# The last half-layer of a decoder in two parts of two token tiles

## The chip, the cores and the metric

The kernel runs on one core of one Trainium2 chip. Its time is the device time of one execution, in microseconds (us), from the first to the last work of the program; several executions are timed and their median is given.

## What is computed

Four decoder blocks run one after the other on `x` of shape 2 x 512 x 128 (batch, tokens, channels), with a context of 32 tokens of 96 channels. Each block has causal or full self-attention, cross-attention on the context, and a feed-forward part, each behind a layer norm. The last block, and within it the last batch, is where the change lies. Cut to what matters of it:

```python
h = _layer_norm(x, n1_w, n1_b)
x = _attention(h, h, q1_w, k1_w, v1_w, o1_w, o1_b) + x
h = _layer_norm(x, n2_w, n2_b)
x = _attention(h, context, q2_w, k2_w, v2_w, o2_w, o2_b) + x
h = _layer_norm(x, n3_w, n3_b)
proj = h @ ff1_w + ff1_b
a, gate = jnp.split(proj, 2, axis=-1)
h = a * jax.nn.gelu(gate, approximate=False)
x = h @ ff2_w + ff2_b + x
```

## The kernel before

One batch has 512 tokens in four tiles of 128 tokens (`TB = 4`). `x` lies in SBUF with the 128 tokens of a tile on the partitions. The three later blocks are worked off as six half-layers, one for each block and batch. A half-layer's self-attention fills TensorE (PE); the cross-attention and feed-forward part of one half-layer is spread out beside the self-attention of the next. The last half-layer (`LAST`) has no next one. So its cross-attention and feed-forward part stand alone at the end of the program, in a function `last_tail` that each engine has. No scheduler is at work there: each engine does its instructions in the order of the code, and semaphores tie the engines to each other.

The steps of the tail, all on four token tiles at once:

- The self-attention's output lies in PSUM bank F0. VectorE (DVE) adds it to `x` (L1239) and takes the statistics of the norm (L1004, then L1009).
- GpSimd (POOL) makes the reciprocal root of the variance with a power (L452 to L457, the power is L455), and later adds a bias row to `x` (L462).
- ScalarE (ACT) normalises the four tiles, one instruction each, into `xhat` (L668). PE transposes them into bank F1 (L1435). ACT applies the norm's weight and bias on the way to `hT` (L677).
- PE makes the cross-attention scores of the four tiles, banks S0 to S0+3 (L1809). DVE takes maxima, differences, sums and reciprocals for one tile after the other (L1250 to L1263), ACT the exponentials (L848), POOL the division (L566).
- PE transposes the probabilities of each tile (L1817), ACT copies them out (L852), and PE multiplies them with the folded value and output weights (L1826), all four tiles into bank F0.
- The same norm again: L1239, L1004, L1009, L452 to L457, L668, L1435, L677.
- Feed-forward: four gate matmuls (L1840) and four value matmuls (L1846) of 512 tokens each, Gelu on ACT (L866), the product on DVE (L1280), and 16 matmuls back to 128 channels (L1861) into bank F0.
- DVE adds these to `x` (L1239), and SyncE (SP) stores the batch with one transfer (L425).

`idle_ones(bank, count)` (L1429) issues matmuls on ones whose result nobody reads. PE runs 22 of them ahead of each of the two norms' transposes, while the other engines do the norm.

The waits that matter for the steps are these few lines:

```python
# PE, ahead of the transposes and of the scores or gates
pe.wait_ge(ln_xhat, nth_ln)
pe.wait_ge(ln_hT, ln_nth(h, CROSS))
# DVE, ahead of the second and of the last sum: all four tiles
dve.wait_ge(co_ready, nth(h, TB, TB - 1))
dve.wait_ge(fo_ready, nth(h))
# SP, ahead of the store of a batch
sp.wait_ge(ff_added, LOOP_LAYERS * B + b + 1)
```

Of the kernel before, what the change touches and what calls it, by code (L numbers as in the profile page):

```python
# [13 lines left out]
HID = 512  # L14
# [53 lines left out]
def decoder_stack_kernel(nc, x_in, ctx_t, tgt_mask, enc_mask, consts, w0_qk, w0, wk0, vec0, rows0,  # L68
# [13 lines left out]
    with ctx:  # L82
# [226 lines left out]

        def cols_of(b):  # L310
            return slice(b * T, (b + 1) * T)
# [35 lines left out]
        def _(sp):  # L347
# [75 lines left out]
            for b in range(B):  # L423
                sp.wait_ge(ff_added, LOOP_LAYERS * B + b + 1)
                sp.dma_start(out_dram[:, rows_of(b), :], x[:, rows_of(b), :]).then_inc(stored, 16)  # L425
            sp.wait_ge(stored, 16 * B)
# [3 lines left out]
        def _(pool):  # L430
# [18 lines left out]

            def rstd_of(nth_ln, b):  # L450
                pool.wait_ge(ln_var, nth_ln)
                steps.add(pool.tensor_tensor(veps[:, rows_of(b)], mv[:, rows_of(b), 1], eps[:, rows_of(b)], ALU.add))  # L452
                steps.add(pool.tensor_tensor(less[:, rows_of(b)], mv[:, rows_of(b), 0], minus[:, rows_of(b)], ALU.mult))
                steps.wait()
                steps.add(pool.tensor_tensor(rstd[:, rows_of(b)], veps[:, rows_of(b)], mhalf[:, rows_of(b)], ALU.pow))  # L455
                steps.wait()
                pool.tensor_tensor(shift[:, rows_of(b)], less[:, rows_of(b)], rstd[:, rows_of(b)], ALU.mult)\  # L457
                    .then_inc(ln_rstd, 1)
# [100 lines left out]
            def last_tail():  # L559
                h, b = LAST, batch_of(LAST)  # L560
                rstd_of(ln_nth(h, CROSS), b)
                bias_of(ln_nth(h, CROSS), b, cross_bias_row(h))
# [5 lines left out]
                rstd_of(ln_nth(h, FF), b)  # L568
                bias_of(ln_nth(h, FF), b, ff_bias_row(h))
# [87 lines left out]
        def _(act):  # L657
# [182 lines left out]
            def last_tail():  # L840
                h, l, b = LAST, layer_of(LAST), batch_of(LAST)
                v = vl[:, l % 2, :]
                normalise_rows(ln_nth(h, CROSS), b)
                finish_turn(ln_nth(h, CROSS), b, F1, v[:, 2:3], v[:, 3:4])
# [14 lines left out]
                exp(3)  # L859
                for t in range(1, TB):  # L860
                    turned(t)
                normalise_rows(ln_nth(h, FF), b)
                finish_turn(ln_nth(h, FF), b, F1, v[:, 4:5], v[:, 5:6])
# [134 lines left out]
        def _(dve):  # L998
            steps = Steps(dve, dve_step)

            def ln_stats(b, x_ready, x_nth):
                dve.wait_ge(x_ready, x_nth)
                for n in range(b * TB, (b + 1) * TB):
                    ins = dve.bn_stats(stats[:, n, :], x[:, n, :])  # L1004
                steps.add(ins)
                steps.wait()
                dve.memset(dve_pad[:, :], 0.0)
                for n in range(b * TB, (b + 1) * TB):
                    ins = dve.bn_aggr(mv[:, n, :], stats[:, n, :])  # L1009
                ins.then_inc(ln_var, 1)  # L1010
# [224 lines left out]
            def last_tail():  # L1235
                h, l, b = LAST, layer_of(LAST), batch_of(LAST)

                def add_rows():
                    return dve.tensor_tensor(x[:, rows_of(b), :], ps[:, F0, :].rearrange("p (t c) -> p t c", c=C),  # L1239
                                             x[:, rows_of(b), :], ALU.add)  # L1240

                dve.wait_ge(op_ready, nth(h))
                dve.wait_ge(bias_added, bias_nth(h - B, ATTN))
                add_rows().then_inc(o_done, 1)
                ln_stats(b, o_done, nth(h))

# [26 lines left out]
                dve.wait_ge(co_ready, nth(h, TB, TB - 1))  # L1273
                dve.wait_ge(bias_added, bias_nth(h, CROSS))
                add_rows().then_inc(c_added, 1)
                ln_stats(b, c_added, nth(h))
# [6 lines left out]
                dve.wait_ge(fo_ready, nth(h))  # L1283
                dve.wait_ge(bias_added, bias_nth(h, FF))
                add_rows().then_inc(ff_added, 1)
# [139 lines left out]
        def _(pe):  # L1425
# [377 lines left out]
            def last_tail():  # L1803
                h, l, b = LAST, layer_of(LAST), batch_of(LAST)
                idle_ones(S0, 22)
                turn_rows(ln_nth(h, CROSS), b, F1)
                pe.wait_ge(ln_hT, ln_nth(h, CROSS))
                for t in range(TB):
                    pe.matmul(ps[:, S0 + t, :], hT[:, tokens_of(b, t)], Gm[:, b, :], start=True, stop=True)\  # L1809
                      .then_inc(c_ready, 1)  # L1810
# [10 lines left out]
                def outs(t):  # L1821
                    pe.wait_ge(ct_done, nth(h, TB, t))
                    if t == 0:
                        pe.wait_ge(o_done, nth(h))
                    for j in range(4):
                        mm = pe.matmul(ps[:, F0, t * C:(t + 1) * C], P2_last[:, t, j, :], Um[:, b, j, :],  # L1826
# [8 lines left out]
                idle_ones(S0, 22)  # L1835
                turn_rows(ln_nth(h, FF), b, F1)
                pe.wait_ge(ln_hT, ln_nth(h, FF))

                def gate(j):
                    pe.matmul(ps[:, S0 + j, :], w_p[:, HID + j * 128:HID + (j + 1) * 128], hT[:, cols_of(b)],  # L1840
                              start=True, stop=True).then_inc(f_ready, 1)

                def value(j):
                    if LAST_VALUE_BANK[j] == S0:
                        pe.wait_ge(f_gelu, nth(h, FC, 0))
                    pe.matmul(ps[:, LAST_VALUE_BANK[j], :], w_p[:, j * 128:(j + 1) * 128], hT[:, cols_of(b)],  # L1846
                              start=True, stop=True).then_inc(f_ready, 1)

                gate(0)
                gate(1)  # L1850
                value(0)
                gate(2)
                value(1)
# [386 lines left out]
```

## Time and profile before

| | us |
|---|---|
| runs before: median of 3 | 1037.31 |
| lowest, highest | 1036.73, 1041.96 |
| the profiled execution, its own time | 1041.56 |
| its span, first to last instruction | 1039.8 |
| PE busy in the span | 987.6 |
| DVE, ACT, POOL busy in the span | 643.9, 582.1, 613.2 |

The span is that of one execution, taken by the profiler; its own time is 1.8 us longer than the span. It lies near the highest of the three runs. A busy PE is one on which a matmul is under way, at either of its clock levels. The tail, from the sum at 995.75 us to the end, is 44 us of the span.

### The profile page before, as it was taken

To read this page: it belongs to the slowest core of one execution; us is meant where nothing else is said; L and a number is where in the kernel's file an instruction comes from. 1 tells how busy PE (TensorE), PEld (TensorE's weight loads), DVE (VectorE), ACT (ScalarE), POOL (GpSimd) and SP (SyncE) were. 2 spreads that over 40 slices of the span, in tenths; PEclk is the share of its full clock that TensorE was granted. 3 is DMA by queue.
4 is the path that set the end of the run, shared out by engine and by line. 5 is a ranking of instruction groups with operands and counts; after the bars stand their busy time and mean duration, and the time that the engine had idled before them with its cause. 6 is when DMAs were issued, how large, how long until landed. Compare 5 with 4: busy or idle time off the path is not lost.

```text
span 1039.8 us, 17482 instructions
## 1 busy us (share of the span) xinstructions
PE 987.6 (95%) x6771; PEld 580.9 (56%) x6771; DVE 643.9 (62%) x1306; ACT 582.1 (56%) x878; POOL 613.2 (59%) x522
## 2 busy tenths in 40 slices
PE   8899898899999999999999999999999999999978
PEld 5555545545466655556545665554655566555546
DVE  4866661467656585666766558577586655856352
ACT  3465635355766456654576645766457664665422
POOL 5224232166676577695767666769576666675621
PEclk9999999989999999999999999999999999999999
DMA  3240101000022000011001200000000000000000
GB/s 92 71 117 17 54 13 42 0 2 1 1 72 72 1 1 2 1 42 41 1 1 40 72 1 1 1 1 1 2 1 1 32 1 2 2 1 11 1 1 11
DMA packets 14082, 21.42 MB, mean 21 GB/s; under 512 B 1840, under 2 KB 11664, under 8 KB 13328
## 3 DMA queue, kind: packets, MB, share of 16 engines
q1 hardware_dynamic: 12848, 19.77, 6.3%
q8 instruction: 55, 0.90, 0.4%
q10 hardware_dynamic: 1056, 0.52, 0.2%
q14 instruction: 27, 0.22, 0.1%
q0 software_dynamic: 96, 0.00, 0.0%
HBM read 17.67 MB, written 0.52 MB: 17 GB/s over the span
## 4 chain that ended last, share of the span: by engine, by line
PE 68%; DVE 18%; ACT 6%; issue 3%; POOL 3%; DMA 1%; SPq 0%; POOLq 0%; ACTq 0%; DVEq 0%
PE ps L1978 12%; PE ps L1961 11%; DVE mcol L1300 4%; PE ps L1937 4%; PE ps L1633 4%; PE ps L1894 3%; PE ps L1923 3%; PE ps L1769 2%; PE ps L1732 2%; PE ps L1501 2%; PE ps L1489 2%; PE ps L1736 2%; PE ps L1464 2%; PE ps L1997 2%; ACT xhat L668 2%
## 5 line engine op out<-in xcount | busy, mean ns | idle before, releaser
L1300 DVE TENSOR_REDUCE mcol<-ps 128x2 f32<-128x1024 f32 x192 | 232.7, 1212 | 137.1 <-PE ps L1937 135.9
L922 ACT ACTIVATE room<-ps 128x1024 f32<-128x1024 f32 x192 | 196.6, 1024 | 204.5 <-PE ps L1961 106.2
L585 POOL TENSOR_TENSOR Psum<-Psum,room 128x1024 f32<-128x1024 f32 x94 | 223.4, 2376 | 29.7 <-ACT room L922 26.5
L1978 PE MATMUL ps<-room,V 128*32 128x512 f32 x1536 | 193.3, 598 | 0.0
L581 POOL TENSOR_TENSOR Psum<-room 128x1024 f32<-128x1024 f32 x48 | 114.0, 2375 | 131.9 <-PE ps L1997 103.7
L1961 PE MATMUL ps<-QK,KD 64*128 64x512 f32 x576 | 101.0, 428 | 4.0 <-ACT room L922 3.8
L1961 PE MATMUL ps<-QK 64*128 64x512 f32 x576 | 103.5, 409 | 0.0
L1937 PE MATMUL ps<-QK 64*128 64x512 f32 x384 | 83.6, 429 | 6.9 <-DVE mcol L1300 6.6
L1978 PEld LDWEIGHTS ps<-room,V 128*32 128x32 f32 x1536 | 40.2, 109 | 70.0 <-issue 61.1
L1961 PEld LDWEIGHTS ps<-QK 64*128 64x128 f32 x576 | 50.8, 185 | 38.5 <-issue 29.4
L707 ACT ACTIVATE room<-ps 128x1024 f32<-128x1024 f32 (+2 forms) x48 | 42.4, 883 | 52.5 <-PE ps L1489 52.4
L1961 PEld LDWEIGHTS ps<-QK,KD 64*128 64x128 f32 x576 | 46.8, 185 | 35.3 <-issue 15.9
L1937 PEld LDWEIGHTS ps<-QK 64*128 64x128 f32 x384 | 36.5, 184 | 52.3 <-issue 26.4
L599 POOL TENSOR_TENSOR room<-O_l,spread 128x512 f32<-128x512 f32 x47 | 60.0, 1277 | 5.4 <-issue 4.6
L668 ACT ACTIVATE xhat<-x,shift,rstd 128x128 f32<-128x128 f32 x96 | 39.5, 482 | 40.0 <-POOL shift L457 40.0
L476 POOL TENSOR_TENSOR pool_pad<-mhalf 128x1 f32<-128x1 f32 x32 | 6.2, 195 | 82.9 <-ACT room L707 82.7
L1304 DVE TENSOR_TENSOR QM<-ps,sel 68x512 fp32r<-68x512 f32 x48 | 33.0, 687 | 34.7 <-PE ps L1943 34.7
L1923 PEld LDWEIGHTS ps<-room,hT 128*128 128x128 f32 x384 | 51.4, 195 | 4.8 <-issue 0.4
L928 ACT ACTIVATE O_l<-ps 128x512 f32<-128x512 f32 x48 | 28.6, 597 | 43.5 <-PE ps L1978 43.4
L1923 PE MATMUL ps<-room,hT 128*128 128x128 f32 x384 | 51.7, 278 | 0.0
L591 POOL TENSOR_TENSOR QK<-K_step,KD 128x384 fp32r<-128x384 f32 x48 | 48.6, 1013 | 5.1 <-ACT KD L907 5.1
L452 POOL TENSOR_TENSOR veps<-mv,eps 128x4 f32<-128x4 f32 x24 | 4.9, 203 | 78.2 <-DVE mv L1009 78.2
(244 smaller groups left out, 1928.5 us busy)
## 6 DMA issues: line engine op xcount, KB each, us to landing
wraw<-in_w_attn SPq DMA_DIRECT2D x3, 1024.0 KB, 5.9
wx<-in_w_cross SPq DMA_DIRECT2D x3, 1024.0 KB, 7.8
room<-in_w_attn SPq DMA_DIRECT2D x3, 1024.0 KB, 5.7
wc<-in_w_ctx SPq DMA_DIRECT2D x3, 768.0 KB, 5.9
wf<-in_w_ff SPq DMA_DIRECT2D x3, 768.0 KB, 5.7
QK<-hTl SPq DMA_DIRECT2D x32, 64.0 KB, 2.0
wqk<-in_w_qk SPq DMA_DIRECT2D x8, 129.0 KB, 2.3
wf<-in_w SPq DMA_DIRECT2D x1, 768.0 KB, 7.1
```

What stands on the lines that cost most here:

```text
L581: pool.tensor_tensor(Psum[:, :, :], Pt[:, c % 2, 0, :, :], Pt[:, c % 2, 1, :, :], ALU.add)\
L585: ins = pool.tensor_tensor(Psum[:, :, :], Psum[:, :, :], Pt[:, c % 2, s, :, :], ALU.add)
L591: pool.tensor_tensor(QK[:, c % RING, KLO, 128:T], K_step[:, c % 2, :], KD[:, c % 2, :].bitcast(f32), ALU.subtract).then_inc(kd_lo, 1)
L599: pool.tensor_tensor(On[:, c % PAIRS, :], Osb, spread[:, :], ALU.mult).then_inc(o_norm, 1)
L668: ins = act.activation(xhat[:, n % TB, :], x[:, n, :], ACT.Identity, bias=shift[:, n:n + 1], scale=rstd[:, n:n + 1])
L707: act.activation(dst, src, ACT.Exp, scale=SCALE0).then_inc(s0_exp, 1)
L922: act.activation(Pt[:, c % 2, s, :, :], ps[:, S0:S0 + 2, :], ACT.Exp, scale=SCALE).then_inc(s_exp, 1)
L1300: dve.tensor_reduce(mcol[:, :, t], ps[:, M0:M0 + 2, :], X, ALU.max, negate=True).then_inc(d_max, 1)
L1923: mm = pe.matmul(ps[:, O_BANK, t * C:(t + 1) * C], hT[:, tokens_of(b, t)], of_v(l, i), start=True, stop=True)
L1937: mm = pe.matmul(ps[:, M0 + e, :], q[own, QHI, t * 128:(t + 1) * 128], q[own, KHI, :], start=True, stop=True)
L1961: mm = pe.matmul(ps[:, S0 + e, :], k_part[own, :], q[own, q_part, :], start=n + s == 0, stop=n == 2 and s > 0, skip_group_check=True)
L1978: mm = pe.matmul(ps[own, O_BANK, :], V[:, c % 2, s, own], Pt[:, c % 2, s, j // 2, :], start=s == 0, stop=s == TB - 1)
```

## The change

The two norms of the tail, the scores, the attention's outputs, the gate and value matmuls and the store are done in two parts, each of two token tiles: tiles 0 and 1, then tiles 2 and 3. Sum, statistics, power, normalisation, transposes and `hT` each run once for each part. The outputs of the attention go to two banks (`OUT_BANK`: F0 and S0), so do the last matmuls (`DOWN_BANK`: F0 and S0+1), and the transposes use a bank of their own for the second part (`turn_bank`). The gate and value matmuls become 16 of 256 tokens instead of 8 of 512. The matmuls on ones become 14 and 12 instead of 22 and 22. ACT calls Gelu once on a pad right behind the last exponential. The batch is stored with two transfers. The first sum of the tail stays whole.

In the diff below, the lines left out are the body of `rstd_rows` and `stats_of` (the old bodies with a slice of rows as argument), and the calls that use them for whole batches elsewhere.

```diff
+        def half_rows(k):
+            return slice(batch_of(LAST) * TB + 2 * k, batch_of(LAST) * TB + 2 * k + 2)
+
+        def half_cols(k):
+            return slice(half_rows(k).start * 128, half_rows(k).stop * 128)
+
+        def turn_bank(part, k):
+            return F1 if k == 0 else X_BANK if part == CROSS else O_BANK
+
+        OUT_BANK, DOWN_BANK = (F0, S0), (F0, S0 + 1)
+
+        def half_ln(part, k):
+            return ln_nth(LAST, CROSS) + 2 * (part == FF) + k
...
-            for b in range(B):
-                sp.wait_ge(ff_added, LOOP_LAYERS * B + b + 1)
-                sp.dma_start(out_dram[:, rows_of(b), :], x[:, rows_of(b), :]).then_inc(stored, 16)
-            sp.wait_ge(stored, 16 * B)
+            for n, done in enumerate((rows_of(0), half_rows(0), half_rows(1))):
+                sp.wait_ge(ff_added, nth(LAST - 1) + n)
+                sp.dma_start(out_dram[:, done, :], x[:, done, :]).then_inc(stored, 16)
+            sp.wait_ge(stored, 16 * 3)
...
+            def rstd_rows(nth_ln, done):
...
-                rstd_of(ln_nth(h, CROSS), b)
-                bias_of(ln_nth(h, CROSS), b, cross_bias_row(h))
+                rstd_rows(half_ln(CROSS, 0), half_rows(0))
+                rstd_rows(half_ln(CROSS, 1), half_rows(1))
+                bias_of(half_ln(CROSS, 1), b, cross_bias_row(h))
...
-                normalise_rows(ln_nth(h, CROSS), b)
-                finish_turn(ln_nth(h, CROSS), b, F1, v[:, 2:3], v[:, 3:4])
+
+                def normalise_half(part, k):
+                    act.wait_ge(ln_rstd, half_ln(part, k))
+                    act.wait_ge(ln_turned, max(half_ln(CROSS, 0) - 1, half_ln(part, k) - 2))
+                    for n in range(half_rows(k).start, half_rows(k).stop):
+                        ins = act.activation(xhat[:, n % TB, :], x[:, n, :], ACT.Identity, bias=shift[:, n:n + 1],
+                                             scale=rstd[:, n:n + 1])
+                    ins.then_inc(ln_xhat, 1)
+
+                def finish_half(part, k, scale, bias):
+                    act.wait_ge(ln_turned, half_ln(part, k))
+                    act.activation(hT[:, half_cols(k)], ps[:, turn_bank(part, k), 256 * k:256 * k + 256], ACT.Identity, bias=bias,
+                                   scale=scale).then_inc(ln_hT, 1)
+
+                normalise_half(CROSS, 0)
+                finish_half(CROSS, 0, v[:, 2:3], v[:, 3:4])
+                normalise_half(CROSS, 1)
+                finish_half(CROSS, 1, v[:, 2:3], v[:, 3:4])
...
                 exp(2)
                 turned(0)
                 exp(3)
+                act.activation(act_pad[:, :], mhalf[:, 0:1], ACT.Gelu)
                 for t in range(1, TB):
                     turned(t)
-                normalise_rows(ln_nth(h, FF), b)
-                finish_turn(ln_nth(h, FF), b, F1, v[:, 4:5], v[:, 5:6])
+                normalise_half(FF, 0)
+                finish_half(FF, 0, v[:, 4:5], v[:, 5:6])
+                normalise_half(FF, 1)
+                finish_half(FF, 1, v[:, 4:5], v[:, 5:6])
...
+                def add_half(k, bank):
+                    done = half_rows(k)
+                    return dve.tensor_tensor(x[:, done, :],
+                                             ps[:, bank, 256 * k:256 * k + 256].rearrange("p (t c) -> p t c", c=C),
+                                             x[:, done, :], ALU.add)
+
+                dve.wait_ge(bias_added, bias_nth(h - B, ATTN))
                 dve.wait_ge(op_ready, nth(h))
-                dve.wait_ge(bias_added, bias_nth(h - B, ATTN))
-                add_rows().then_inc(o_done, 1)
-                ln_stats(b, o_done, nth(h))
+                dve.tensor_tensor(x[:, rows_of(b), :], ps[:, F0, :].rearrange("p (t c) -> p t c", c=C),
+                                  x[:, rows_of(b), :], ALU.add).then_inc(o_done, 1)
+                for k in range(2):
+                    stats_of(half_rows(k), o_done, nth(h))
...
-                dve.wait_ge(co_ready, nth(h, TB, TB - 1))
                 dve.wait_ge(bias_added, bias_nth(h, CROSS))
-                add_rows().then_inc(c_added, 1)
-                ln_stats(b, c_added, nth(h))
+                for k in range(2):
+                    dve.wait_ge(co_ready, nth(h, TB, 2 * k + 1))
+                    add_half(k, OUT_BANK[k]).then_inc(c_added, 1)
+                    stats_of(half_rows(k), c_added, nth(h) + k)
...
-                dve.wait_ge(fo_ready, nth(h))
                 dve.wait_ge(bias_added, bias_nth(h, FF))
-                add_rows().then_inc(ff_added, 1)
+                for k in range(2):
+                    dve.wait_ge(fo_ready, nth(h) + k)
+                    add_half(k, DOWN_BANK[k]).then_inc(ff_added, 1)
...
-                idle_ones(S0, 22)
-                turn_rows(ln_nth(h, CROSS), b, F1)
-                pe.wait_ge(ln_hT, ln_nth(h, CROSS))
-                for t in range(TB):
-                    pe.matmul(ps[:, S0 + t, :], hT[:, tokens_of(b, t)], Gm[:, b, :], start=True, stop=True)\
-                      .then_inc(c_ready, 1)
+
+                def turn_half(part, k):
+                    pe.wait_ge(ln_xhat, half_ln(part, k))
+                    for t in (2 * k, 2 * k + 1):
+                        mm = pe.transpose(ps[:, turn_bank(part, k), t * 128:(t + 1) * 128], xhat[:, t, :], ident)
+                    mm.then_inc(ln_turned, 1)
+
+                idle_ones(S0, 14)
+                for k in range(2):
+                    turn_half(CROSS, k)
+                    pe.wait_ge(ln_hT, half_ln(CROSS, k))
+                    for t in (2 * k, 2 * k + 1):
+                        pe.matmul(ps[:, S0 + t, :], hT[:, tokens_of(b, t)], Gm[:, b, :], start=True, stop=True)\
+                          .then_inc(c_ready, 1)
 
                 def turn(t):
                     pe.wait_ge(c_norm, nth(h, TB, t))
...
                     pe.wait_ge(ct_done, nth(h, TB, t))
                     if t == 0:
                         pe.wait_ge(o_done, nth(h))
+                    if t == 2:
+                        pe.wait_ge(c_sub, nth(h, TB, 0))
                     for j in range(4):
-                        mm = pe.matmul(ps[:, F0, t * C:(t + 1) * C], P2_last[:, t, j, :], Um[:, b, j, :],
+                        mm = pe.matmul(ps[:, OUT_BANK[t // 2], t * C:(t + 1) * C], P2_last[:, t, j, :], Um[:, b, j, :],
                                        start=j == 0, stop=j == 3)
                     mm.then_inc(co_ready, 1)
 
...
                     turn(t)
                     outs(t - 1)
                 outs(TB - 1)
-                idle_ones(S0, 22)
-                turn_rows(ln_nth(h, FF), b, F1)
-                pe.wait_ge(ln_hT, ln_nth(h, FF))
-
-                def gate(j):
-                    pe.matmul(ps[:, S0 + j, :], w_p[:, HID + j * 128:HID + (j + 1) * 128], hT[:, cols_of(b)],
-                              start=True, stop=True).then_inc(f_ready, 1)
-
-                def value(j):
-                    if LAST_VALUE_BANK[j] == S0:
-                        pe.wait_ge(f_gelu, nth(h, FC, 0))
-                    pe.matmul(ps[:, LAST_VALUE_BANK[j], :], w_p[:, j * 128:(j + 1) * 128], hT[:, cols_of(b)],
-                              start=True, stop=True).then_inc(f_ready, 1)
-
-                gate(0)
-                gate(1)
-                value(0)
-                gate(2)
-                value(1)
-                gate(3)
-                value(2)
-                value(3)
-                pe.wait_ge(c_added, nth(h))
+
+                def gate(j, k):
+                    return pe.matmul(ps[:, S0 + j, 256 * k:256 * k + 256], w_p[:, HID + j * 128:HID + (j + 1) * 128],
+                                     hT[:, half_cols(k)], start=True, stop=True)
+
+                def value(j, k):
+                    return pe.matmul(ps[:, LAST_VALUE_BANK[j], 256 * k:256 * k + 256], w_p[:, j * 128:(j + 1) * 128],
+                                     hT[:, half_cols(k)], start=True, stop=True)
+
+                idle_ones(M0 + 1, 12)
+                turn_half(FF, 0)
+                pe.wait_ge(ln_hT, half_ln(FF, 0))
+                pe.wait_ge(c_added, nth(h) + 1)
+                for j in range(FC):
+                    gate(j, 0)
+                turn_half(FF, 1)
+                value(0, 0)
+                pe.wait_ge(ln_hT, half_ln(FF, 1))
+                gate(0, 1).then_inc(f_ready, 1)
+                gate(1, 1).then_inc(f_ready, 1)
+                value(0, 1).then_inc(f_ready, 1)
+                gate(2, 1).then_inc(f_ready, 1)
+                value(1, 0)
+                value(1, 1).then_inc(f_ready, 1)
+                gate(3, 1).then_inc(f_ready, 1)
+                value(2, 0)
+                value(2, 1).then_inc(f_ready, 1)
+                pe.wait_ge(f_gelu, nth(h, FC, 0))
+                value(3, 0)
+                value(3, 1).then_inc(f_ready, 1)
                 for j in range(FC):
                     pe.wait_ge(f_u, FC * h + j + 1)
+                    if j == 0:
+                        pe.wait_ge(f_gelu, nth(h, FC, 1))
                     for t in range(TB):
-                        mm = pe.matmul(ps[:, F0, t * C:(t + 1) * C], U4[:, j, t * 128:(t + 1) * 128], w_2[:, j, :],
-                                       start=j == 0 and t == 0, stop=j == FC - 1, skip_group_check=True)
-                mm.then_inc(fo_ready, 1)
+                        mm = pe.matmul(ps[:, DOWN_BANK[t // 2], t * C:(t + 1) * C], U4[:, j, t * 128:(t + 1) * 128], w_2[:, j, :],
+                                       start=j == 0 and t % 2 == 0, stop=j == FC - 1, skip_group_check=True)
+                        if j == FC - 1 and t % 2 == 1:
+                            mm.then_inc(fo_ready, 1)
```

On PE, the place between the last self-attention matmul and the first transpose of probabilities stood so before (L1429: matmuls on ones, L1435: transposes of `xhat`, L1809: scores, L1817: transposes of probabilities):

```order
L1429 MATMUL ps<-ones_r 128x512 x22
L1435 MATMUL ps<-cst,xhat 128x128 [waits ln_xhat]
L1435 MATMUL ps<-cst,xhat 128x128 x3
L1809 MATMUL ps<-Gm,hT 128x512 [waits ln_hT]
L1809 MATMUL ps<-Gm,hT 128x512 x3
L1817 MATMUL ps<-cst,late 128x128 [waits c_norm]
```

and stands so now (L1476, L1856, L1864, L1872 are the same four):

```order
L1476 MATMUL ps<-ones_r 128x512 x14
L1856 MATMUL ps<-cst,xhat 128x128 [waits ln_xhat]
L1856 MATMUL ps<-cst,xhat 128x128
L1864 MATMUL ps<-Gm,hT 128x512 [waits ln_hT]
L1864 MATMUL ps<-Gm,hT 128x512
L1856 MATMUL ps<-cst,xhat 128x128 [waits ln_xhat]
L1856 MATMUL ps<-cst,xhat 128x128
L1864 MATMUL ps<-Gm,hT 128x512 [waits ln_hT]
L1864 MATMUL ps<-Gm,hT 128x512
L1872 MATMUL ps<-cst,late 128x128 [waits c_norm]
```

The scores of the first part now wait for two transposed tiles, and the transposes of the second part stand behind them.

On PE, the feed-forward part began so before (L1840: gates, L1846: values):

```order
L1429 MATMUL ps<-ones_r 128x512 x22
L1435 MATMUL ps<-cst,xhat 128x128 [waits ln_xhat]
L1435 MATMUL ps<-cst,xhat 128x128 x3
L1840 MATMUL ps<-hT,wf 128x512 [waits ln_hT]
L1840 MATMUL ps<-hT,wf 128x512
L1846 MATMUL ps<-hT,wf 128x512
L1840 MATMUL ps<-hT,wf 128x512
L1846 MATMUL ps<-hT,wf 128x512
L1840 MATMUL ps<-hT,wf 128x512
L1846 MATMUL ps<-hT,wf 128x512
```

and begins so now (L1476 ones, L1856 transposes, L1894 gates, L1898 values):

```order
L1476 MATMUL ps<-ones_r 128x512 x12
L1856 MATMUL ps<-cst,xhat 128x128 [waits ln_xhat]
L1856 MATMUL ps<-cst,xhat 128x128
L1894 MATMUL ps<-hT,wf 128x256 [waits c_added,ln_hT]
L1894 MATMUL ps<-hT,wf 128x256 x3
L1856 MATMUL ps<-cst,xhat 128x128 [waits ln_xhat]
L1856 MATMUL ps<-cst,xhat 128x128
L1898 MATMUL ps<-hT,wf 128x256
L1894 MATMUL ps<-hT,wf 128x256 [waits ln_hT]
L1894 MATMUL ps<-hT,wf 128x256
L1898 MATMUL ps<-hT,wf 128x256
L1894 MATMUL ps<-hT,wf 128x256
```

All four gates of the first part stand ahead of the second part's transposes, one value matmul behind them, and then a wait for the second part of `hT`.

On ACT, the end of the attention and the second norm stood so before (L848 exponentials, L852 copies of transposed probabilities, L668 and L677 the norm, L866 Gelu):

```order
L848 ACTIVATE late<-late 128x512 [waits c_sub]
L852 ACTIVATE room<-ps 128x512 [waits ct_ready] x3
L668 ACTIVATE xhat<-x,shift,rstd 128x128 [waits ln_turned,ln_rstd]
L668 ACTIVATE xhat<-x,shift,rstd 128x128 x3
L677 ACTIVATE hT<-ps,vl 128x512 [waits ln_turned]
L866 ACT_TABLE_LOAD
L866 ACTIVATE room<-ps,vl 128x512 [waits f_ready] x4
```

and stands so now (L883, L887, L867, L873, L904; L895 is the Gelu on the pad):

```order
L883 ACTIVATE late<-late 128x512 [waits c_sub]
L895 ACT_TABLE_LOAD
L895 ACTIVATE act_pad<-mhalf 128x1
L887 ACTIVATE room<-ps 128x512 [waits ct_ready] x3
L867 ACTIVATE xhat<-x,shift,rstd 128x128 [waits ln_turned,ln_rstd]
L867 ACTIVATE xhat<-x,shift,rstd 128x128
L873 ACTIVATE hT<-ps,vl 128x256 [waits ln_turned]
L867 ACTIVATE xhat<-x,shift,rstd 128x128 [waits ln_turned,ln_rstd]
L867 ACTIVATE xhat<-x,shift,rstd 128x128
L873 ACTIVATE hT<-ps,vl 128x256 [waits ln_turned]
L904 ACTIVATE room<-ps,vl 128x512 [waits f_ready] x4
```

The load of the Gelu table has moved from behind the second norm to between the last exponential and the copy of tile 1. The normalisation of the second part stands behind `hT` of the first.

## Rows read from the trace of the kernel before

**Rows 1.** The page: busy us of each engine, share of the span, instructions

```profile
PE 987.6 (95%) x6771; PEld 580.9 (56%) x6771; DVE 643.9 (62%) x1306; ACT 582.1 (56%) x878; POOL 613.2 (59%) x522
```

**Rows 2.** Chain that ended last, first norm (start us, us, what)

```profile
995.75 0.70 DVE x L1239
996.48 0.87 DVE stats L1004 x4
...
997.49 0.29 DVE mv L1009 x3
...
998.28 1.03 POOL rstd L455
...
999.62 1.66 ACT xhat L668 x4
...
1001.32 0.67 PE ps L1435 x4
...
1002.01 0.79 ACT hT L677
...
1002.84 1.14 PE ps L1809 x2
```

**Rows 3.** The same chain, from the attention's outputs to the last sum

```profile
1012.08 1.71 PE ps L1826 x8
...
1016.70 1.86 PE ps L1826 x16
...
1018.58 0.70 DVE x L1239
...
1025.67 1.98 PE ps L1840 x4
...
1032.80 3.58 PE ps L1861 x32
...
1036.41 0.69 DVE x L1239
```

**Rows 4.** Stretches: sum; PE, PEld, DVE, ACT, POOL busy; clock; DMA share, GB/s

```profile
1006.54:1008.80 2.26, 0.00 (x0) 0.00 (x0) 2.19 (x5) 0.63 (x1) 1.05 (x1) 1.00 0.00 0
1008.80:1010.96 2.16, 0.76 (x4) 0.42 (x5) 2.09 (x5) 1.23 (x2) 1.05 (x1) 0.60 0.00 0
1010.96:1016.00 5.04, 5.04 (x24) 5.04 (x25) 1.73 (x5) 1.82 (x3) 2.06 (x2) 0.50 0.00 0
```

**Rows 5.** The same view: last of five stretches at clock 0.50, and their sum

```profile
1009.22:1016.04 6.82, 5.43 (x27) 5.09 (x26) 3.40 (x8) 2.76 (x5) 3.10 (x3) 0.50 0.00 0
sum 20.47, PE 19.08 PEld 14.56 DVE 7.95 ACT 8.62 POOL 9.40; mean PE 3.82 PEld 2.91 DVE 1.59 ACT 1.72 POOL 1.88
```

**Rows 6.** Timeline: matmuls on ones, table load, first Gelu, the store

```profile
1018.30 5.26 PE L1429 MATMUL ps<-ones_r 128*128 128x512 f32 x22
...
1025.63 1.28 ACT L866 ACT_TABLE_LOAD   x1
...
1026.93 1.45 ACT L866 ACTIVATE room<-ps,vl 128x512 f32<-128x512 f32 x2
...
1037.13 0.38 SPq L425 DMA_DIRECT2D out<-x  x1
```

**Rows 7.** Groups by form, whole span (busy us, mean ns of one, idle before)

```profile
L1289 DVE TENSOR_TENSOR QK<-ps,QK 128x128 fp32r<-128x128 f32 x48 | 13.9, 290 | 44.1 <-ACT QK L903 43.6
...
L1004 DVE BATCH_NORM_STATS2 stats<-x 128x6 f32<-128x128 f32 x96 | 20.9, 281 | 2.6 <-DMA v<-in_vec 1.8
...
L668 ACT ACTIVATE xhat<-x,shift,rstd 128x128 f32<-128x128 f32 x96 | 39.5, 482 | 40.0 <-POOL shift L457 40.0
...
L718 ACT ACTIVATE K2T<-ps,v 128x64 f32<-128x64 f32 x1 | 0.3, 315 | 1.1 <-PE ps L1529 1.1
...
L457 POOL TENSOR_TENSOR shift<-less,rstd 128x4 f32<-128x4 f32 x24 | 4.9, 206 | 1.9
```

**Rows 8.** The page's DMA issues (KB each, us to landing)

```profile
QK<-hTl SPq DMA_DIRECT2D x32, 64.0 KB, 2.0
```

More of the change, by code:

```diff
@@ L448, in _ @@
             pool.memset(Vpad[:, 0:TB, :, :], 0.0).then_inc(zeroed_v, 1)
-            def rstd_of(nth_ln, b):
[L451 to L458, printed above, removed]
+            def rstd_rows(nth_ln, done):
+                pool.wait_ge(ln_var, nth_ln)
+                steps.add(pool.tensor_tensor(veps[:, done], mv[:, done, 1], eps[:, done], ALU.add))
+                steps.add(pool.tensor_tensor(less[:, done], mv[:, done, 0], minus[:, done], ALU.mult))
+                steps.wait()
+                steps.add(pool.tensor_tensor(rstd[:, done], veps[:, done], mhalf[:, done], ALU.pow))
+                steps.wait()
+                pool.tensor_tensor(shift[:, done], less[:, done], rstd[:, done], ALU.mult)\
+                    .then_inc(ln_rstd, 1)
+            def rstd_of(nth_ln, b):
+                rstd_rows(nth_ln, rows_of(b))
             def bias_of(nth_ln, b, row):
@@ L567, in last_tail @@
                                        ALU.mult).then_inc(c_norm, 1)
-                rstd_of(ln_nth(h, FF), b)
-                bias_of(ln_nth(h, FF), b, ff_bias_row(h))
+                rstd_rows(half_ln(FF, 0), half_rows(0))
+                rstd_rows(half_ln(FF, 1), half_rows(1))
+                bias_of(half_ln(FF, 1), b, ff_bias_row(h))
             def zero_blocks(l):
@@ L1001, in ln_stats, with stats_of @@
             def ln_stats(b, x_ready, x_nth):
+                stats_of(rows_of(b), x_ready, x_nth)
+            def stats_of(done, x_ready, x_nth):
                 dve.wait_ge(x_ready, x_nth)
-                for n in range(b * TB, (b + 1) * TB):
+                for n in range(done.start, done.stop):
                     ins = dve.bn_stats(stats[:, n, :], x[:, n, :])
@@ L1007, in ln_stats @@
                 dve.memset(dve_pad[:, :], 0.0)
-                for n in range(b * TB, (b + 1) * TB):
+                for n in range(done.start, done.stop):
                     ins = dve.bn_aggr(mv[:, n, :], stats[:, n, :])
@@ L1236, in last_tail @@
                 h, l, b = LAST, layer_of(LAST), batch_of(LAST)
-                def add_rows():
-                    return dve.tensor_tensor(x[:, rows_of(b), :], ps[:, F0, :].rearrange("p (t c) -> p t c", c=C),
-                                             x[:, rows_of(b), :], ALU.add)
+                def add_half(k, bank):
[4 more added lines that the diff above has]
+                dve.wait_ge(bias_added, bias_nth(h - B, ATTN))
                 dve.wait_ge(op_ready, nth(h))
-                dve.wait_ge(bias_added, bias_nth(h - B, ATTN))
-                add_rows().then_inc(o_done, 1)
-                ln_stats(b, o_done, nth(h))
+                dve.tensor_tensor(x[:, rows_of(b), :], ps[:, F0, :].rearrange("p (t c) -> p t c", c=C),
+                                  x[:, rows_of(b), :], ALU.add).then_inc(o_done, 1)
+                for k in range(2):
+                    stats_of(half_rows(k), o_done, nth(h))
                 def centre(t):
```

## The prediction

> **What bounds the kernel now.** I read the page first. PE has a matmul under way for 987.6 us of the span, 95% [rows 1], so almost nowhere does another engine set the time. The tail is the exception, and the change lies there alone. So I read the chain that ended last through the two norms and the feed-forward part [rows 2, 3], then the busy time and the granted clock in stretches of the tail [rows 4, 5], then single instructions in the timeline [rows 6].
>
> The chain shows a norm as a line of steps on four engines, each waiting for all four tiles of the one before. From the end of the sum (996.45 us) to the first score (1002.84) it takes 6.39 us [rows 2]. The second time, the last output matmul ends at 1018.56 and the first gate starts at 1025.67: 7.11 us, the sum included [rows 3]. Behind each norm stands full work: DVE is busy for 2.19 of 2.26 us and 2.09 of 2.16 us behind the scores [rows 4], and PE runs gates, values and last matmuls without a gap from 1025.67 to the sum at 1036.41 [rows 3]. So a norm that ends earlier moves everything behind it. PE's clock was at its lower level, 0.50 (1.2 GHz), from 1009.22 to 1016.04, after PE had been idle for 2.26 us and busy for only 0.76 of the next 2.16 [rows 4, 5]; output matmuls took 1.71 us a tile there and 0.93 (1.86 for two) at the upper level [rows 3].
>
> **First norm.** It now ends for the scores with tiles 0 and 1. What each step of two tiles saves against four:
> - Statistics: four took 0.87, one alone 0.28 [rows 2, 7], so a step costs 0.20 and two fall away: 0.39. The second statistic saves two of the three steps in 0.29 [rows 2]: 0.19.
> - The power on POOL: 1.03 for 4 columns [rows 2], and no row has it for 2. Another POOL operation of the same 4 columns takes 0.206 [rows 7]. If the rest goes with the columns, two cost 0.61 and 0.41 is saved; if it is fixed, nothing is. I take 0.41, since the same size costs five times as much with a power as without one, which looks like work for each element. The lower end stays at 0.
> - Normalisation: four in 1.66, one 0.48 [rows 2, 7], so 0.39 a step: two save 0.79.
> - Transposes: 0.67 for four, one step 0.11: 0.22 saved.
> - `hT`: 0.79 for 512 columns [rows 2], 0.315 for 64 [rows 7], so about 0.27 less for 256.
>
> Together 2.27 us, 1.86 with a fixed power. The first score starts near 1000.6. The second part must not hold DVE up later: PE finishes two scores at 0.86 each by 1002.3, transposes tiles 2 and 3, ACT needs 0.52, and the third score is there at about 1004.5. DVE wants it 3.5 us after the first maximum, near 1005.3. So the cover is 0.8 us. POOL's second chain and its bias (1.3 us) end before 1003, over 2 us before the first division. The 14 matmuls on ones end before 999, ahead of the transposes at 999.5.
>
> **Attention.** DVE's chain moves as a whole by 2.27 us. The table load now stands on ACT ahead of the copy of tile 1's probabilities; queued behind it are the copies of tiles 1 to 3, for which PE waits. It costs 1.28, the first Gelu followed it by 0.02 us [rows 6], and the pad's Gelu adds about 0.2: the copy comes at most 1.5 us later. Between the transposes of tile 1 and the outputs that need this copy PE has the outputs of tile 0 and the transposes of tile 2: 1.71 + 0.85 us at the lower clock, 0.93 + 0.44 at the upper, and the copy itself takes 0.6 of them only where it isn't covered by waiting for POOL. So 0 to 0.25 shows, and I take 0.1. The Trainium skill (ScalarE: Activation LUTs, What ACT_TABLE_LOAD costs) gives a drain of about 1.38 us beside a load of 1.28. By that the copy would come up to 2.9 us later, and the sum would be 0.3 to 1.5 less; the Gelu 0.02 us behind the load in this trace speaks against it.
>
> **Second norm.** Call E the end of the last output matmul (1018.56 before). The first part needs only tiles 0 and 1, whose outputs end about 2.3 us before E. Its sum costs 0.42 (0.69 for 512 columns, 0.29 for 128 [rows 3, 7]), and the steps above add some 3.1: ready at E+1.2, with a fixed power E+1.6. But PE first runs its matmuls on ones. 22 took 5.26 [rows 6], so 12 take 2.8 from E-0.26, and the transposes start at E+2.6. This row decides, not the norm. Transposes 0.45, `hT` 0.52: the gates start at E+3.6 instead of E+7.1.
>
> Then the second part comes between. Four half gates of 0.43 (0.86 is a whole one) last to E+5.3; the second `xhat` is ready at about E+4.5, so the transposes follow at once, and `hT` ends at E+6.3. PE covers this with one value matmul to E+6.0 and waits 0.3. Eleven half matmuls (4.73), 3.58 for the last ones [rows 3] and 0.27 of latency end at E+14.9. Before it was E+17.85. That is 2.95 us. Gelu and product have room: the last product ends near E+12.1 and is wanted at E+14.0. The added waits on `c_sub`, `c_added` and the first two Gelus have been met by then.
>
> **End.** The last sum falls from 0.69 to 0.42: 0.28. From 1037.13 the store took 2.67 to the span's end, 0.38 of it the issue [rows 6]. It is now two transfers. The first is issued 0.4 us earlier, so the second doesn't queue behind its issue. A transfer of 64 KB lands in 2.0 us [rows 8], the old one of 256 KB in 2.3; so the gain lies between 0 and 0.3 and I take 0.2.
>
> **Sum.** 2.27 - 0.1 + 2.95 + 0.28 + 0.2 = 5.6 us. Against the profiled execution, 1041.56 (span 1039.8 and 1.76 around it), that is 1036.0. That execution lies 4.25 above the median of the runs, 1037.31, and the runs themselves spread to 1041.96. Five stretches at the lower clock, 20.47 us with PE busy for 19.08 [rows 5], cost up to half of that, so a run with fewer of them explains such a spread; four of the five lie before the tail and stay. I count from the median: 1037.31 - 5.6 = 1031.7. If the shorter idle stretch of PE in the attention spares it the lower level, some 1.9 more can be won (four tiles at 0.78 are 3.1, less what PE then waits for POOL's divisions, estimated at 1.2); and the lowest run lies 0.6 below the median. The low end is 1029.2.
>
> **Rivals.**
> 1. *The pieces bring less.* The power is fixed (-0.4), the table shows 0.25, the store brings nothing (-0.2), or PE waits for the second `hT` longer than 0.3. The sum is then 4.2 to 4.9: 1032.4 to 1033.1. For it speaks that no row has the power for two columns. Chance 0.22.
> 2. *The gain is there, but the median falls on executions like the profiled one.* 1036.0 to 1036.4. One of three runs and the profiled one were of that kind. Chance 0.16.
> 3. *Fewer matmuls on ones let the clock fall.* If the upper level were lost behind the outputs, each us of PE work there would take two. About 12.6 us of such work stand between E and the last sum, so over all of it the end would move to 1044.3. The gain is gone from 5.6 us of work on, and it is slower by over 0.5% from 10.8. Stretches as long as those of before, 3.4 to 6.8 us, cost 1.7 to 3.4: 1033.4 to 1035.1. Against it: the lower level came after PE had been idle [rows 4], and the new gaps here are below 0.7 us. The Trainium skill (TensorE: Matmul & The Clock Gate, Part 1) calls the throttled level the default that activity releases, which speaks for this rival. Nearly all of the work at the lower level: 0.04; a short stretch: 0.05.
> 4. *The feed-forward part gets another bound:* a product on DVE or a Gelu late by over 1.9 us, the room above. 1033 to 1035. Chance 0.03.
>
> **How the numbers follow.** 0.50 is left for the forecast. A measurement here can tell about 0.5%, 5.2 us, so the limit is 1032.1, only 0.4 above it. Faster: the forecast and 0.02 of rival 1's upper edge, 0.52. Slower: 0.04. Same: the rest, 0.44. The range runs from 1029.2 to the 1036.3 of rival 2. The forecast's own range is 1029.2 to 1032.2.
>
> **What would show it.** In the profile after: the first score some 2.3 us earlier against the first sum; two power rows of 0.6 us each (1.0 refutes it); the transposes of the second norm behind the 12th matmul on ones, not behind `xhat`; one wait of about 0.3 us on PE for the second `hT`; about 14.9 us from the last output to the last sum. A clock below 1.00 behind the outputs, or a table load that holds ACT for over 1.5 us, would make it wrong.

## The result, and the profile after

Over 14 runs each the median is 1034.37 us (1030.06 to 1036.88) against 1040.49 (1036.12 to 1043.51) before. The ratio is 0.994, with a 95% interval of 0.9922 to 0.9958. The forecast of 1031.7 was counted from the 1037.31 of the first three runs; the 14 place the kernel before 3.2 us higher. The difference of the medians is 6.1 us, and 5.6 was forecast.

Runs of one kernel spread over 7 us, and the granted clock goes with it: the changed kernel's run of 1030.06 had a mean clock of 0.998, that of 1036.83 one of 0.988. So the pieces below are read from the tail of the traces, from the start of its first sum to the end of the span: 44.08 us before, 37.93 after.

The chain that ended last, in the changed kernel, through the first norm (start us, us, what), answers to [rows 2]:

```profile
995.04 0.70 DVE x L1287
...
995.77 0.49 DVE stats L1045 x2
...
996.40 0.16 DVE mv L1050
...
997.05 0.72 POOL rstd L469
...
998.07 0.89 ACT xhat L867 x2
...
999.00 0.45 PE ps L1856 x2
...
999.47 0.57 ACT hT L873
...
1000.09 1.14 PE ps L1864 x2
```

The steps of the norm are shorter, and none has gone; the sum, which stays whole, and the first score take what they took. From the start of the sum to the first score it is now 5.04 us instead of 7.09.

The same chain from the attention's outputs (L1883) to the last sum, which answers to [rows 3]:

```profile
1009.21 1.71 PE ps L1883 x8
...
1011.77 0.95 PE ps L1883 x8
...
1013.16 1.84 PE ps L1883 x16
1015.01 2.77 PE ps L1476 x12
1017.77 0.23 PE ps L1856 x2
...
1018.03 0.57 ACT hT L873
...
1018.65 1.99 PE ps L1894 x8
1020.64 0.23 PE ps L1856 x2
...
1020.90 0.57 ACT hT L873
...
1021.52 1.13 PE ps L1894 x4
...
1026.53 3.14 PE ps L1927 x28
...
1029.70 0.02 DVEq L1331
...
1029.76 0.80 DVE x L1281 x2
```

Before, the second norm was a line of DVE, POOL and ACT steps. Now the matmuls on ones (L1476) stand in the chain in their place, and the gates start 3.64 us behind the last output (at 1015.00) instead of 7.1. Behind the first part's gates the second part's transposes and `hT` are on the chain too. DVEq is an entry of DVE's queue.

Stretches of the changed kernel at the lower clock (low stretches below; columns as in [rows 4]): the first one of the program, the one in the attention, and the sum of all four up to there:

```profile
45.80:52.63 6.83, 6.83 (x31) 6.12 (x31) 4.99 (x13) 2.14 (x4) 4.09 (x9) 0.50 0.09 24
...
1008.36:1011.78 3.42, 3.42 (x18) 3.42 (x17) 1.57 (x4) 2.57 (x4) 2.06 (x2) 0.50 0.00 0
sum 17.08, PE 17.08 PEld 14.57 DVE 8.32 ACT 7.64 POOL 9.67; mean PE 4.27 PEld 3.64 DVE 2.08 ACT 1.91 POOL 2.42
```

Before, the attention's stretch was 6.82 us long and PE waited for 1.39 of it [rows 5]. Now PE works through all of it, and the upper level is back after half the time. That the one follows from the other isn't shown: the stretch at 45.80 lasted 6.83 us with PE busy throughout.

The gain of 6.15 us in the tail by its stages, each from first to last event in the two traces:

| stage | before | after | gain | forecast |
|---|---|---|---|---|
| first sum to first score | 7.09 | 5.04 | 2.05 | 2.27 |
| first score to end of the last output | 15.70 | 14.92 | 0.78 | -0.1 |
| last output to end of the last matmul | 17.83 | 15.10 | 2.73 | 2.95 |
| last matmul to end of the last sum | 0.73 | 0.46 | 0.27 | 0.28 |
| end of the last sum to end of the span | 2.73 | 2.41 | 0.32 | 0.2 |

### The profile page after: what moved, and what is told of

Read it like the earlier page. It is cut to its first block, busy times and chain, and to the rows that moved or that the text cites. A ratio compares the mean times of both kernels' runs of the same rounds, so it can differ in the third digit from the quotient of the medians.

```text
span 1033.0 us, 17498 instructions
## 1 busy us (share of the span) xinstructions
PE 981.7 (95%) x6769; PEld 580.0 (56%) x6769; DVE 644.1 (62%) x1310; ACT 582.6 (56%) x881; POOL 615.1 (60%) x530
## 4 chain that ended last, share of the span: by engine, by line
PE 69%; DVE 18%; ACT 5%; POOL 3%; issue 3%; DMA 1%; SPq 0%; POOLq 0%; DVEq 0%; ACTq 0%
PE ps L2045 12%; PE ps L2028 11%; DVE mcol L1347 4%; PE ps L2004 4%; PE ps L1680 4%; PE ps L1961 3%; PE ps L1990 3%; PE ps L1816 2%; PE ps L1779 2%; PE ps L1548 2%; PE ps L1536 2%; PE ps L1511 2%; PE ps L1783 2%; PE ps L2064 2%; PE ps L1963 2%
## 5 line engine op out<-in xcount | busy, mean ns | idle before, releaser
L687 ACT ACTIVATE xhat<-x,shift,rstd 128x128 f32<-128x128 f32 x88 | 36.2, 483 | 28.1 <-POOL shift L471 28.1
L1961 PE MATMUL ps<-hTh,Wh 128*128 128x512 f32 x96 | 48.4, 504 | 1.6 <-DVE K_step L1338 0.8
```

The costliest lines, as they stand in the source:

```text
L1961: pe.matmul(ps[:, X_BANK, :], Wh[:, i, own], hTh[:, cols], start=True, stop=False)
```

## The experiments

All ten compare with the kernel before or with the changed kernel. Seven of them were run once; of these the tail and its stages are read, not the time. Each reading of a trace is of one execution.

**One half at a time.** The first kernel is the one before with only the first norm and the scores in two parts; the second is the changed one with only these whole again.

```diff
 # first kernel, PE, against the kernel before; DVE, POOL and ACT likewise in two parts
-                idle_ones(S0, 22)
-                turn_rows(ln_nth(h, CROSS), b, F1)
-                pe.wait_ge(ln_hT, ln_nth(h, CROSS))
+                idle_ones(S0, 14)
+                for k in range(2):
+                    pe.wait_ge(ln_xhat, half_ln(k))
...
 # second kernel, DVE, against the changed kernel; POOL, ACT and PE likewise whole
-                for k in range(2):
-                    stats_of(half_rows(k), o_done, nth(h))
+                stats_of(rows_of(b), o_done, nth(h), 2)
```

> The kernel before with the first norm and the scores alone in two parts (14 matmuls on ones ahead of them); the second norm, the feed-forward part, the banks and the store as before. The tail from its first sum to the end of the span is 44.05 us before and 37.96 after the whole change. My theory, that each norm gives its own piece: 2.0 us from the first norm and, if the clock is low in the attention for 3.4 instead of 6.8 us, up to 0.9 more: a tail of 41.1 to 42.1. Rival, that the first part pays only together with the second (PE's clock or POOL takes it back in the attention): 43.5 to 44.1. Time against before: 0.997 to 0.998, or 1.000.

Measured: a tail of 41.23 us, with a low stretch of 3.41 in the attention. The stages are those of the changed kernel to the last output (5.03 and 14.91) and those of the kernel before behind it (21.29 to the end of the span, as before). Against before the ratio is 0.9992 (0.9974 to 1.001).

> The changed kernel with the first norm and the scores whole again and 22 matmuls on ones ahead of them. My theory: the second norm, the gates and the end give 3.25 us whatever the first norm does, so the tail is 40.8 us where the clock in the attention is low for 6.8 us, and 39.9 where it is low for 3.4. Rival as for the other half: 42 or more. Time against before: 0.997.

Measured: a tail of 40.49, from the last output to the end of the span 17.94 (17.97 with the whole change). The first score comes 7.21 us behind the first sum. The ratio is 0.9982 (0.9962 to 1.0002).

The first tail lies where the theory had it. The second lies 0.6 us above the 39.9 that the theory gave for a low stretch of 3.4 us. Its stretch has that length, but it begins 7.61 us behind the first sum, in the scores, and not in the attention behind them; from the first score to the last output this kernel takes 15.33 us (14.92 with the whole change), and its first score comes 0.12 later than before. Behind the last output both kernels are within 0.03 us of the kernel whose second norm they have. So the second norm gives its piece whatever the first does, and the first gives its own without the second. The times don't show it. Both intervals hold no change. The second holds its forecast too, the first only the upper end of it, 0.998: the 2.85 us of its tail, 0.79 of them from the stage with the low stretch, would be 0.9973, just outside.

**Matmuls on ones ahead of the second norm's transposes: 22, 7, and none in the tail.**

```diff
-                idle_ones(M0 + 1, 12)
+                idle_ones(M0 + 1, 22)
 # in the next kernel 7; in the third 0, and 0 instead of 14 ahead of the first norm's transposes
```

> The changed kernel with 22 instead of 12 matmuls on ones ahead of the second norm's transposes. My theory, that these matmuls and not the norm decide when the transposes start: ten more at 0.227 us each move the transposes from 2.6 to 4.9 us behind the last output, and the tail from its first sum is 2.3 us longer, 40.2. Rival, that the norm decides: the tail stays within 0.3 of 37.96.

Measured: a tail of 40.19. The first gate starts 5.91 us behind the last output, 2.27 later than with 12.

> The changed kernel with 7 instead of 12 matmuls on ones ahead of the second norm's transposes. My theory: the normalised first part is ready 1.14 us before the 12th is done, so the transposes start 1.1 us earlier and the tail is 36.9. Rival from the prediction, that fewer of them let the clock fall to 0.50 in the feed-forward part: a stretch at 0.50 behind the outputs, and a tail of 38.5 or more.

Measured: a tail of 36.32, with the clock at 1.00 from the first sum to the store. The timeline of this kernel (the matmuls on ones, the first part's normalisation, its transposes, the gates):

```profile
1014.77 1.87 PE L1476 MATMUL ps<-ones_r 128*128 128x512 f32 x7
...
1015.58 0.88 ACT L867 ACTIVATE xhat<-x,shift,rstd 128x128 f32<-128x128 f32 x2 [1.78 <-POOL shift L471]
...
1016.51 0.44 PE L1856 MATMUL ps<-cst,xhat 128*128 128x128 f32 x2
...
1017.60 1.56 PE L1894 MATMUL ps<-hT,wf 128*128 128x256 f32 x6 [0.66 <-ACT hT L873]
```

The transposes now follow the normalisation (1016.46), not the ones. In the changed kernel the normalisation was ready as early, and the transposes came 1.14 us later:

```profile
1015.59 0.88 ACT L867 ACTIVATE xhat<-x,shift,rstd 128x128 f32<-128x128 f32 x2 [1.79 <-POOL shift L471]
...
1017.61 0.38 PE L1856 MATMUL ps<-cst,xhat 128*128 128x128 f32 x2
```

So the 12 matmuls on ones set the start of the gates, and five of them cost 1.05 us (3.64 to 2.59). The tail is shorter by another 0.56, all of it between the first score and the last output (14.36 instead of 14.92): this execution has no low stretch in the attention, and the two other traces with the pad and without one there take 14.36 as well (one store, and PE busy in the gaps, both below).

> The changed kernel without any matmul on ones in the tail. PE is then idle for some 4 us in the first norm and 1.5 us in the second. My theory: the clock goes to 0.50 from the first norm on, as it did behind the idle PE of the attention, the scores take 1.7 us each for some of their time, and from the first sum to the last output it is 20.5 to 23 us instead of 19.4 to 20.0; the second norm gives its 1.1 us all the same, as with seven of them. Rival, that the matmuls on ones do nothing in this kernel: 19.4 to 20.0, and a tail of 36.3 to 36.9.

Measured: a tail of 40.59, 21.98 us from the first sum to the last output. Two stretches of this kernel at the lower clock, from the first norm on and behind the second:

```profile
993.08:1006.73 13.65, 9.16 (x16) 3.97 (x16) 7.09 (x20) 4.49 (x9) 4.74 (x10) 0.50 0.00 0
1016.98:1020.39 3.41, 3.41 (x8) 2.62 (x9) 0.00 (x0) 0.88 (x2) 1.32 (x2) 0.50 0.00 0
```

The gates start 2.60 us behind the last output, as with seven, but the low stretch behind it takes the gain back: the last matmul ends 15.74 us behind the last output, against 14.05 with seven. So in this execution the low stretches came where the matmuls on ones were missing, in both norms; with 12 there are too many of them in the second. The two norms lost theirs together, and no second execution was profiled.

**The table load.**

```diff
                 exp(3)
-                act.activation(act_pad[:, :], mhalf[:, 0:1], ACT.Gelu)
                 for t in range(1, TB):
```

> The changed kernel without the Gelu on the pad, so that the table is loaded ahead of the first true Gelu, behind the second part's hT. My theory, that the load is hidden in either place: in the attention PE needs the copy of tile 1 later than it comes, and in the feed-forward part a first Gelu 0.5 us later still leaves the last product over 1 us ahead of its matmuls. The feed-forward part from the last output to the last sum stays at 15.1 us within 0.1. Rival, that the load was worth moving: 0.5 to 1.3 us longer there. Rival on the other side, that it costs in the attention: from the first score to the last output 0.25 us or more shorter at the same clock.

Measured: the last matmul ends 15.09 us behind the last output (15.10). The load stands behind the second `hT` on ACT. The first Gelu starts 7.77 us behind the last output instead of 7.25, and the last matmul comes no later for it:

```profile
1023.34 1.28 ACT L903 ACT_TABLE_LOAD   x1
1024.63 1.84 ACT L903 ACTIVATE room<-ps,vl 128x512 f32<-128x512 f32 x3
```

From the first sum to the last output it is 19.13 us, with no low stretch. Executions with the pad and without a low stretch there have 19.40 (seven ones) and 19.39 (one store, below). So the pad costs 0.26 us at the upper clock and gains nothing: the rival on the other side was right in size.

**One store instead of two.**

```diff
-            for n, done in enumerate((rows_of(0), half_rows(0), half_rows(1))):
+            for n, done in ((0, rows_of(0)), (2, rows_of(1))):
...
-            sp.wait_ge(stored, 16 * 3)
+            sp.wait_ge(stored, 16 * 2)
```

> The changed kernel with the batch stored by one transfer behind both halves of the last sum. From the end of the last sum to the end of the span it is 2.73 us before and 2.41 after. My theory, that a transfer of half the size behind one that is already under way saves this: 2.7 us again, the tail 0.3 longer. Rival, that two transfers only share one queue: 2.4 within 0.1.

Measured: 2.73 us from the end of the last sum to the end of the span. The store in two gives 0.32.

**The second part's transposes earlier.**

```diff
-                for j in range(FC):
-                    gate(j, 0)
+                gate(0, 0)
+                gate(1, 0)
                 turn_half(FF, 1)
+                gate(2, 0)
+                gate(3, 0)
                 value(0, 0)
```

> The changed kernel with the second part's transposes behind two half gates instead of four. The second xhat is ready 4.36 us behind the last output, two gates end at 4.6, so the transposes need not wait, hT of the second part is done by 5.7 and PE is busy with gates and a value until 6.1. My theory: PE's wait for the second hT goes, and the first gate of the second part starts at 6.1 instead of 6.5; the last matmul ends at 14.7 instead of 15.1. Rival, that the wait is not the cost but the change between kinds of matmul: it stays at 15.0 to 15.1.

Measured: the last matmul ends 14.62 us behind the last output. In the chain of this kernel PE goes from the transposes through gates and a value to the second part's gates without a gap (the changed kernel's chain above has `hT`, 0.57, between them):

```profile
1019.88 0.22 PE ps L1856 x2
1020.10 0.87 PE ps L1894 x4
1020.97 0.43 PE ps L1898 x2
1021.40 0.86 PE ps L1894 x4
```

The wait for the second `hT` was 0.48 us of the path.

**PE busy in the attention's gaps, and all of it together.**

```diff
+                idle_ones(O_BANK, 5)
                 turn(0)
+                idle_ones(O_BANK, 6)
                 for t in range(1, TB):
 # the next kernel: this, 7 instead of 12, the early transposes, and no Gelu on the pad
```

> The changed kernel with 5 more matmuls on ones behind the scores and 6 behind the transposes of tile 0's probabilities, where PE is idle for 1.4 and 1.5 us. My theory, that the low clock of the attention comes from this idle time: no stretch at 0.50 there in this execution, and 19.4 us from the first sum to the last output as in the two runs that had none. Rival, that it comes whatever PE does there: a stretch at 0.50 and 19.9. If the added matmuls stand in the way of the transposes: over 19.4 at a clock of 1.00.

Measured: no low stretch in the attention, and 19.40 us from the first sum to the last output. Alone this doesn't tell the theories apart: three executions without these matmuls (seven ones, no pad, one store) had no low stretch there either.

> The changed kernel with what the runs so far point to: 7 matmuls on ones ahead of the second norm's transposes, those of the second part behind two half gates, no Gelu on the pad, and the 5 and 6 matmuls on ones in the attention. My theory, that these pieces add up: 19.1 us from the first sum to the last output, 2.6 to the first gate, last matmul 13.7 behind the last output, tail 35.6 to 35.8 against 37.96, and against the kernel before a ratio of 0.992. Rival, that two of them cover the same time (seven matmuls on ones bring the second xhat too late for the early transposes): last matmul at 14.0, tail 36.0 to 36.1.

Measured: a tail of 35.77; 19.13 to the last output, 2.60 to the first gate, and the last matmul ends 13.76 behind the last output. Three stretches of its attention and the start of the second norm:

```profile
1004.90:1006.00 1.10, 1.10 (x6) 0.58 (x4) 1.06 (x3) 0.00 (x0) 1.03 (x1) 1.00 0.00 0
1006.00:1008.10 2.10, 2.03 (x11) 1.42 (x10) 2.03 (x5) 1.17 (x2) 1.05 (x1) 1.00 0.00 0
1008.10:1014.20 6.10, 5.47 (x46) 5.24 (x47) 2.97 (x12) 2.36 (x4) 2.93 (x5) 1.00 0.00 0
```

The pieces add up but for 0.2 us. Seven ones (1.05) and the early transposes (0.48) would put the last matmul at 13.57. It ends at 13.76, because the second part's transposes now wait for their normalisation: it ends 3.65 us behind the last output, and they start at 3.70. So the rival's mechanism is there, at a smaller size than it had.

In this execution the low stretches ahead of the tail begin at 45.7, 212.9 and 230.0; those of the changed kernel (45.8, 213.1, 230.1), of the first kernel above and of the one with early transposes lie at the same places, and all three of these have a fourth in the attention, 13.3 to 13.5 us behind the first sum. Here it is missing. That speaks for the idle time as its cause; one execution doesn't settle it. Nor does idle time stand ahead of every low stretch: before the one at 230.12 of the changed kernel PE was busy without a gap for 6.82 us.

Over 9 runs the median is 1033.0 (1028.3 to 1036.49) against 1040.93 before, the ratio 0.9932 (0.9908 to 0.9956). This version beats the kernel before; that it beats the changed one, by 2.2 us (0.56 of them the low stretch), the tails show and the times can't.

## Why the prediction was right, and where its sizes were off

**First norm.** 2.05 us for a forecast of 2.27. Two of the doubts are settled by rows. The power takes 0.72 us for two columns against 1.03 for four: it is neither fixed nor wholly by the column (forecast 0.61), and 0.1 less is saved. `hT` took 0.57 instead of 0.52, and statistics and aggregates saved 0.51 instead of 0.58. The second part stayed covered, as forecast: DVE asked for the third score 3.54 us behind the first maximum, and didn't wait for it.

**Attention.** The forecast let the tail move as a whole and took off 0.1 for the table load. The load costs 0.26 at the upper clock. Beside a low stretch it shows nothing: the stage takes 14.91 in the first kernel of the experiments, which loads the table in the feed-forward part, and 14.92 in the changed one. The drain that the Trainium skill gives (ScalarE: Activation LUTs, What ACT_TABLE_LOAD costs) isn't there: in the kernel without the pad the first Gelu follows the load by 0.01 us. What was mis-sized is the clock. The forecast kept it for the lower end of the range, as 1.9 us for no low stretch at all. The trace after has a shorter one (3.42 us for 6.82), and this stage gave 0.78 instead of -0.1; where there is none, as with seven ones, it gives 1.34. It isn't a sure part of the change: it hangs on the execution, and the kernel before has one trace, so what its attention takes without a low stretch stays open. The forecast's reading of what went ahead of the stretch before is also a little off: it began at 1009.22, 0.42 us into the 2.16 that are given as its run-up.

**Second norm.** The step that mattered, that 12 matmuls on ones and not the norm decide, held: transposes at 2.6, gates at 3.64 (forecast 3.6). The kernels with 22 and 7 show it from both sides. The stall for the second `hT`, forecast at 0.3 us, is 0.48 by the kernel with early transposes, and the end came at 15.1 instead of 14.9.

**End.** The half sum and the half store gave 0.59 for 0.48: 0.27 from the sum as forecast, 0.32 from the store, for which the forecast had taken 0.2 out of 0 to 0.3. One cost was not seen, and it lies ahead of the tail. The order of the two waits in front of the first sum is changed, and DVE now starts it 0.09 us behind PE instead of 0.02, with an entry of its queue between. The tail, counted from that sum, leaves these 0.07 us out. The half sum that ends the program has one wait, and follows PE as closely as the whole sum did.

**The rivals.** Pieces that bring less (4.2 to 4.9): without the attention the pieces bring 5.37 us where 5.70 was forecast, and the clock made up for it. That the sum of 6.15 passed the forecast is luck of the executions compared: with the attention at the forecast's -0.1 it would be 5.27. A lower clock from fewer matmuls on ones: behind the outputs it came in no trace with 12 or 7, and it came in the one with none. Another bound in the feed-forward part: no, even with the Gelu table loaded there. The median among longer executions: this is why 1034.37 and not 1031.7 was measured. The term that was mis-sized is the base, 1037.31 of three runs, where 14 give 1040.49. So the time lies outside the forecast's own range (1029.2 to 1032.2) and inside the whole one only by the room that was left for this rival. It also lies where rivals 3 and 4 had theirs, but the traces show neither.

## What to carry to other kernels

At the end of a program nothing hides a step on all tiles, so a norm in two parts lets the next stage start without the second part's steps (7.09 to 5.04 us in the first norm); look then for what was tuned to the old length, here the filler matmuls, which became the longest wait. Such fillers should end just ahead of the work they keep the clock for: five too many cost 1.05 us, none at all 2.0 to 2.6 up to the last output and 1.7 behind it, in the one execution profiled. Where runs spread by more than the gain, read the stages between two fixed events in the traces, and compare the low stretches of the clock first.

## What the runs showed of the hardware

- POOL's power: 1.03 us for 128 x 4, 0.72 for 128 x 2, so about 0.16 for a column and 0.4 for the rest by an estimate from these two, if it is linear.
- A low stretch of the clock lasted 3.41, 6.83 or 13.65 us in these traces. PE waited in some of the longer ones (1.39 of 6.82 before, 4.5 of 13.65 without matmuls on ones) and not in others (0 of 6.83 at the start of the changed kernel).
- Some low stretches came behind idle time of PE (the one in the attention before, [rows 4]), one behind 6.82 us of PE without a gap (at 230.12 in the changed kernel).
- Two waits stand ahead of the tail's first sum. With the one that is met last in front, DVE starts 0.02 us behind PE; with it behind the other, 0.09 us. So it is in all twelve kernels, but no run changes this order alone.
